# A fused conv, attention and mixture-of-experts kernel: batches go depth first, with wider one-hots

### What is the reference?

```python
x = x + gamma * conv_attention(x)            # softmax over rows, per batch
t = tokens(x)                                # (8, 256, 192)
z = layernorm(t)
k, q, v = split(z @ kqv_w.T + kqv_b)         # 12 heads of 16
kp, qp = prm_exp(k, w), prm_exp(q, w)        # random features, per head
y = (qp @ (kp.T @ v)) / (qp @ kp.sum() + D_EPS)   # per batch and head
t = t + y @ proj_w.T + proj_b
z = layernorm(t)
gates = softmax(z @ gate_w + gate_b)         # 8 experts, the best 2 of each token, normalised
t = t + sum_e combine[:, e] * (gelu(z @ w1[e] + b1[e]) @ w2[e] + b2[e])
```

### Which lines change?

The list of steps is written out in full. y, yT, proj and the second norm of a batch stand in it between the kqv and feat of later chunks. Since the two norms' steps are now mixed, their counters go by the position in the list (NTH), z_done is one semaphore per norm, and the z buffers of the first norm lie apart. The GpSimd weight splits (half_down) are steps of the list. Groups for routing are batches 0-2, 3-5 and 6-7, formerly 0-1, 2-4 and 5-7. A pair of tiles gets its one-hots by two wide operations, formerly eight narrow ones. In the expert stage ScalarE splits the next block's rows after its fourth hidden tile, formerly after the sixth, and VectorE's part likewise stands before its third low part.

```diff
-GROUPS = ((0, 2), (2, 5), (5, 8))
+GROUPS = ((0, 3), (3, 6), (6, 8))
...
+ORDER = """
+qkv.0 qkv.1 qkv.2 qkv.3 vT.0 scores.0 norm.0 scores.1 betaT.0 betaT_copy.0 norm.1 scores.2 betaT.1 attn.0
+betaT_copy.1 norm.2 scores.3 betaT.2 attn.1 betaT_copy.2 norm.3 scores.4 betaT.3 attn.2 betaT_copy.3 norm.4
+scores.5 betaT.4 attn.3 attn_copy.0 betaT_copy.4 norm.5 scores.6 betaT.5 attn.4 betaT_copy.5 norm.6 attnT.0
+scores.7 attn.5 betaT.6 norm.7 t0.0 stats0.0 t0.1 z0.0 stats0.1 betaT.7 betaT_copy.6 betaT_copy.7 t0.2 attn.6
+zT0.0 stats0.2 attn.7 z0.1 attn_copy.1 lo0.0 z0.2 zT0.1 lo0.1 warm.0 attnT.1 zT0.2 t0.3 stats0.3 t0.4 z0.3 lo0.2
+t0.5 kqv.0 stats0.4 zT0.3 stats0.5 t0.6 stats0.6 t0.7 z0.4 lo0.3 feat.0 proj_bias.0 kv.0 z0.5 kqv.1 proj_bias.1
+proj_bias.2 y.0 zT0.4 stats0.7 z0.6 kv.1 lo0.4 feat.1 zT0.5 yT.0 zT0.6 lo0.5 kv.2 y.1 proj.0 expert_weights.0
+z0.7 kv.3 lo0.6 stats1.0 y.2 yT.1 y.3 z1.0 proj_bias.3 proj.1 yT.2 zT0.7 stats1.1 z1.1 lo0.7 yT.3 kqv.2 proj.2
+stats1.2 feat.2 zT1.0 lo1.0 kqv.3 kv.4 proj.3 proj_bias.4 kv.5 y.4 feat.3 zT1.1 yT.4 y.5 proj_bias.5 lo1.1 z1.2
+proj.4 stats1.3 zT1.2 yT.5 kv.6 gate.0 stats1.4 proj_bias.6 lo1.2 z1.3 gate.1 y.6 zT1.3 lo1.3 kv.7 proj.5 gate.2
+stats1.5 yT.6 route.0 y.7 z1.4 proj.6 pos.0 pos.1 stats1.6 pos.2 z1.5 zT1.4 yT.7 zT1.5 slots.0 hots.0 hots.1
+hots.2 proj_bias.7 lo1.4 proj.7 lo1.5 z1.6 expert_weights.1 half_down4.0 stats1.7 gate.3 gate.4 gate.5 route.1
+zT1.6 inv.0 z1.7 zT1.7 half_down4.1 lo1.6 pos.3 pos.4 pos.5 lo1.7 slots.1 hots.3 gate.6 gate.7 hots.4 inv.1
+half_down5.0 route.2 inv.2 inv.3 pos.6 pos.7 half_down5.1 half_down6.0 hots.5 slots.2 inv.4 hots.6 inv.5 hots.7
+inv.6 inv.7 places.0 half_down6.1 turn.0 b2.0 b2.2 b2.4 b2.6 b2.1 b2.3 b2.5 b2.7
+"""
...
+def ordinals(order):
+
+    seen, got = {}, {}
+    for step, i in order:
+        got[step, i] = seen.get(step, 0)
+        seen[step] = got[step, i] + 1
+    return got
...
-                    pool.wait_ge(mean_done, 2 * (m + 1))
+                    nth = NTH[step, i]
+                    pool.wait_ge(mean_done, 2 * (nth + 1))
                     nc.gpsimd.tensor_scalar(pair(var_eps[:, ln], u), pair(mean_var[:, ln], u)[:, :, 1],
                                             LN_EPS, None, ALU.add).then_inc(eps_done, 1)
...
-                    if ln and u >= 2:
-                        half_down(D_EARLY + u // 2, u % 2)
+                elif step == "half_down":
+                    half_down(*i)
...
-                    dve.wait_ge(rstd_done, u + 1)
+                    dve.wait_ge(rstd_done, NTH["stats", i] + 1)
...
-                    link(nc.vector.tensor_tensor(place[:, tt], pos_bank[:, 2 * lo * E:2 * hi * E].rearrange("p (t e) -> p t e", e=E),
-                                                 number("base").unsqueeze(1).broadcast_to([P, n, E]), ALU.add))
                     if hi == BATCH:
                         link(nc.vector.tensor_scalar(held_i[:], pos_bank[:, TT * E:(TT + 1) * E], float(P - 1), None, ALU.add))
                     for r in range(2):
-                        nc.vector.scalar_tensor_tensor(out=place_2[:, tt, r], in0=rank[:, tt], scalar=float(r), in1=place[:, tt],
+                        nc.vector.scalar_tensor_tensor(out=place_2[:, tt, r], in0=rank[:, tt], scalar=float(r),
+                                                       in1=pos_bank[:, 2 * lo * E:2 * hi * E].rearrange("p (t e) -> p t e", e=E),
+                                                       op0=ALU.is_equal, op1=ALU.mult).then_inc(places_read, 1)
+                        nc.vector.scalar_tensor_tensor(out=token_at[:, tt, r], in0=rank[:, tt], scalar=float(r),
+                                                       in1=number("token")[:, tt].unsqueeze(2).broadcast_to([P, n, E]),
                                                        op0=ALU.is_equal, op1=ALU.mult).then_inc(top, 1)
                     chain[0] += 2
                     dve.wait_ge(top, chain[0])
+                    dve.wait_ge(places_read, 2 * (i + 1))
                     link(nc.vector.tensor_reduce(code_f[:, tt], place_2[:, tt], AX.X, ALU.add))
                     link(nc.vector.tensor_copy(code[:, tt], code_f[:, tt]))
                     nc.vector.tensor_scalar(parts[:, 0, tt], code[:, tt], P - 1, None, ALU.bitwise_and).then_inc(top, 1)
                     chain[0] += 1
                     link(nc.vector.tensor_scalar(parts[:, 1, tt], code[:, tt], 7, None, ALU.logical_shift_right))
                     link(nc.vector.tensor_copy(parts_f[:, :, tt], parts[:, :, tt]))
+                    link(nc.vector.tensor_tensor(block_hot[:, tt], count_sb[:, 0:TT].unsqueeze(1).unsqueeze(1).broadcast_to([P, n, 2, TT]),
+                                                 parts_f[:, 1, tt].unsqueeze(3).broadcast_to([P, n, 2, TT]), ALU.is_equal))
                 elif step == "hots":
                     if i >= BATCH // 2:
                         dve.wait_ge(inv_filled, i - BATCH // 2 + 1)
-                    for t in (2 * i, 2 * i + 1):
-                        for r in range(2):
-                            nc.vector.tensor_scalar(in_lane[:, t % (TT // 2), r], count_sb[:], parts_f[:, 0, t, r:r + 1], None,
-                                                    ALU.is_equal).then_inc(in_lane_done, 1)
-                            nc.vector.tensor_scalar(in_block[:, t % (TT // 2), r], count_sb[:], parts_f[:, 1, t, r:r + 1],
-                                                    number("token")[:, t:t + 1], ALU.is_equal, ALU.mult).then_inc(in_lane_done, 1)
+                    at, four = 2 * i % (TT // 2), "p t r x -> p (t r) x"
+                    nc.vector.tensor_tensor(in_lane[:, at:at + 2].rearrange(four), count_sb[:].unsqueeze(1).broadcast_to([P, 4, P]),
+                                            pair(parts_f[:, 0], i).rearrange("p t r -> p (t r)").unsqueeze(2).broadcast_to([P, 4, P]),
+                                            ALU.is_equal).then_inc(in_lane_done, 1)
+                    nc.vector.tensor_tensor(in_block[:, at:at + 2].rearrange(four).rearrange("p a (e b) -> p a e b", e=E),
+                                            pair(token_at, i).rearrange(four).unsqueeze(3).broadcast_to([P, 4, E, TT]),
+                                            pair(block_hot, i).rearrange(four).unsqueeze(2).broadcast_to([P, 4, E, TT]),
+                                            ALU.mult).then_inc(in_lane_done, 1)
...
                     for m in range(KT):
                         gelu_tile(j, m)
-                        if m == 2 and j:
-                            pass
-                    if j + 1 < NT:
-                        split_rows(j + 1)
+                        if m == 3 and j + 1 < NT:
+                            split_rows(j + 1)
...
-            def low_hidden(j):
-
-                for p in range(3):
+            def low_hidden(j, parts):
+
+                for p in parts:
...
             for j in range(NT + 1):
                 if j < NT:
-                    low_hidden(j)
+                    low_hidden(j, (0, 1))
                 if j + 1 < NT:
                     low_rows(j + 1)
+                if j < NT:
+                    low_hidden(j, (2,))
                 if j:
                     whole_out(j - 1)
```

More of the change, by code:

```diff
@@ L75, in number_columns @@
     out, at = {}, 0
-    for name, n in (("token", TT), ("base", E), ("one_more", E), ("pick", 3 * E), ("block", 1), ("half", NH), ("pad", NH)):
+    for name, n in (("token", TT), ("one_more", E), ("pick", 3 * E), ("block", 1), ("half", NH), ("pad", NH)):
         out[name] = slice(at, at + n)
@@ L87 @@
 LAST_WARM = 14
-def schedule():
[L96 to L170, removed]
-    return out
@@ new lines @@
+"""
+def schedule():
+    out = []
+    for word in ORDER.split():
+        step, i = word.split(".")
+        if step[:-1] in ("stats", "z", "zT", "lo") and step[-1] in "01":
+            out.append((step[:-1], (int(step[-1]), int(i))))
+        elif step[:-1] == "half_down":
+            out.append(("half_down", (int(step[-1]), int(i))))
+        else:
+            out.append((step, int(i)))
+    return out
+def ordinals(order):
[4 more added lines that the diff above has]
+    return got
@@ L193, in conv_attn_moe_kernel @@
     order = schedule()
+    NTH = ordinals(order)
+    READ = {}
+    for n, key in enumerate(order):
+        READ[key] = len([1 for step, _ in order[:n] if step == "slots"])
     JOB = {}
@@ L235, in conv_attn_moe_kernel @@
         t_tok = own.tile("t_tok", [TT, C])
-        z_tok = own.tile("z_tok", [Z_RING, 2, C])
+        z_tok1 = own.tile("z_tok1", [Z_RING, 2, C])
         bn6 = own.tile("bn6", [2, TT, 6])
@@ L254, in conv_attn_moe_kernel @@
         combine = own.tile("combine", [TT, E])
-        place = own.tile("place", [TT, E])
         place_2 = own.tile("place_2", [TT, 2, E])
@@ L259, in conv_attn_moe_kernel @@
         parts = own.tile("parts", [2, TT, 2], I32)
-        parts_f = own.tile("parts_f", [2, TT, 2])
+        parts_f = own.tile("parts_f", [2, TT, 2], F16)
```

(65 more changed lines are left out.)

### Where does the old version spend its time?

The page is one execution under the profiler, slowest core; times in us unless marked ns, Lnnn a source line. Parts: engine busy times, 40 slices in busy tenths (PEclk is TensorE's granted clock), DMA queues, the critical chain, the costliest instruction groups (busy, mean ns, idle before and its releaser), DMA issues.

```text
span 465.2 us, 6902 instructions
## 1 busy us (share of the span) xinstructions
PE 383.9 (83%) x2282; PEld 311.9 (67%) x2282; DVE 236.9 (51%) x619; ACT 197.9 (43%) x516; POOL 212.3 (46%) x208
## 2 busy tenths in 40 slices
PE   8978879799999997656333479899898989989975
PEld 5744435387877675434321379899898989989935
DVE  0158887778533256545679423544444444444302
ACT  1025544244332233112100157676867767668502
POOL 0267778625610058134200633555756466653430
PEclk9568999899999999555555568999999999999996
DMA  6989886200110015020100785677776777774338
GB/s 157 257 288 337 289 312 235 103 1 0 45 59 1 0 47 147 24 75 23 26 0 4 256 310 195 160 256 220 197 240 179 235 207 225 241 176 119 36 48 248
DMA packets 34746, 69.51 MB, mean 149 GB/s; under 512 B 10208, under 2 KB 26296, under 8 KB 30744
## 3 DMA queue, kind: packets, MB, share of 16 engines
q1 hardware_dynamic: 25208, 55.38, 36.2%
q0 software_dynamic: 8352, 12.65, 12.7%
q10 hardware_dynamic: 1152, 1.05, 0.7%
HBM read 49.99 MB, written 19.07 MB: 148 GB/s over the span
## 4 chain that ended last, share of the span: by engine, by line
PE 39%; DMA 18%; DVE 16%; issue 8%; POOL 4%; ACT 2%; SPq 0%; POOLq 0%; DVEq 0%; ACTq 0%
DMA acc_dram<-y_out,token_rows 15%; PE bank L1240 14%; DVE scores_e L1002 3%; POOL acc_dram L782 3%; PE bank L1517 3%; PE bank L1412 2%; PE bank L1411 2%; PE bank L1383 2%; PE bank L1297 2%; DVE in_block L1139 2%; PE bank L1518 1%; DVE in_lane L1137 1%; DMA rows_in<-z_dram,token_rows 1%; PE bank L1392 1%; PE bank L1328 1%
## 5 line engine op out<-in xcount | busy, mean ns | idle before, releaser
L1240 PE MATMUL bank<-gz_hi,u_ring 128*128 128x256 f32 (+1 forms) x414 | 86.7, 291 | 12.6 <-issue 8.5
L782 POOL DMA_INDIRECT acc_dram<-y_out,token_rows x39 | 63.2, 1621 | 58.5 <-DMA acc_dram<-y_out,token_rows 49.9
L1208 DVE TENSOR_TENSOR h_lo<-h_f,h_hi 128x512 fp32r<-128x512 f32 (+1 forms) x69 | 42.3, 614 | 83.7 <-ACT h_f L915 83.7
L1240 PEld LDWEIGHTS bank<-gz_hi,u_ring 128*128 128x128 f32 x414 | 72.3, 200 | 14.5 <-issue 14.4
L914 ACT ACTIVATE h_hi<-bank,u_ring 128x256 fp32r<-128x256 f32 (+1 forms) x138 | 63.5, 460 | 30.0 <-PE bank L1240 29.9
L1240 PE MATMUL bank<-gz_lo,u_ring 128*128 128x256 f32 (+1 forms) x276 | 74.7, 289 | 0.0
L1517 PE MATMUL bank<-d_all,h_hi 128*128 x234 | 70.0, 365 | 0.0
L771 POOL DMA_INDIRECT rows_in<-z_dram,token_rows x39 | 39.4, 1011 | 60.9 <-DVE token_rows L1180 34.6
L915 ACT ACTIVATE h_f<-bank,u_ring 128x256 f32<-128x256 f32 (+1 forms) x138 | 64.0, 464 | 0.0
L1518 PE MATMUL bank<-d_all,h_lo 128*128 x234 | 58.8, 251 | 0.0
L1240 PEld LDWEIGHTS bank<-gz_lo,u_ring 128*128 128x128 f32 x276 | 55.2, 200 | 0.0
(11 more groups left out here) (208 smaller groups left out, 798.1 us busy)
## 6 DMA issues: line engine op xcount, KB each, us to landing
u_ring<-u_dram SPq DMA_DIRECT2D x23, 1155.0 KB, 5.4
u_dram<-u_split SPq DMA_DIRECT2D x8, 1155.0 KB, 5.2
w_raw<-in_w_dram SPq DMA_DIRECT2D x8, 768.0 KB, 6.8
w_raw<-in_w_dram POOLq DMA_DIRECT2D x6, 576.0 KB, 4.2
t_tok<-in_x_tok_dram SPq DMA_DIRECT2D x1, 1536.0 KB, 8.8
z_dram<-z_tok SPq DMA_DIRECT2D x8, 192.0 KB, 2.0
acc_dram<-t_tok SPq DMA_DIRECT2D x8, 192.0 KB, 5.3
w_raw<-in_w_dram SPq DMA_DIRECT2D x2, 576.0 KB, 8.5
```

Source lines behind the costliest of these rows:

```text
L782: nc.gpsimd.indirect_dma_start(acc_dram, bass.IndirectOffsetOnAxis(ap=token_rows[:, h:h + 1], axis=0), y_out[:, 2 * (j % 2) + k], None, co ...
L1208: nc.vector.tensor_tensor(h_lo[j % 2][:, two, 0:w], h_f[:, q % 3, :, 0:w], h_hi[j % 2][:, two, 0:w].bitcast(F32), ALU.subtract).then_inc(h ...
L1240: ins = mm(dst, a, b, start=(k == 0), stop=(k == len(terms) - 1))
```

### How long did it take before?

| | us |
|---|---|
| median of 3 runs | 470.28 |
| lowest, highest | 464.06, 470.31 |
| profiled execution | 467.02 |
| its span | 465.2 |

### What did the forecast say?

TensorE was taken to run out of work, not speed, between 180 and 232 us. 24 + 4.5 + 0.5 = 29 us, about 27 after a little lost to in-order engines, gave 443 us from 470.3, range 430 to 457.

### Faster or slower?

| | before | after |
|---|---|---|
| median, us (runs) | 468.34 (4) | 437.36 (4) |
| lowest, highest | 464.06, 470.31 | 435.53, 442.50 |
| profiled execution | 467.02 | 435.53 |
| its span | 465.2 | 433.7 |

A forecast was written before the change was run, and what follows sets the result against it.

The forecast's parts named there:

- The rows split at block four: Expert stage: splitting the next block's rows earlier moves work TensorE was not waiting for; counted as 0.
- The order: Routing stretch, 180 to 232 us: early batches' chains run between later chunks' products while TensorE is busy; 24 us gained.
- Wide one-hots and smaller groups: Behind the last gate: two wide operations a pair, three pairs left, 4.5 us less; routing two batches, not three, perhaps 0.5.
- The way to the slower side: Chunk products stop behind late ScalarE, GpSimd or VectorE: eight stops of 4 us, about 480 us; slower by over 2%: 0.03.

### Why the total came out as forecast while two of its steps missed

The forecast was 443 us, as 24 us from the order, 5 from one-hots and routing groups, 0 from the row split, less a little lost. Measured were 437.36 us after 468.34. About half of the gain came from a step that the sum had at zero. The order brought 10 us less than forecast and the split 13 to 15 more: that the total came out near the forecast is luck, two errors that cancelled.

**The cause of the outcome.** Two causes of about one size. The earlier place of the row split in the expert stage: alone on the kernel before, it gave 454.3 us against 469.5; in the kernel after, with the split put back to its old place, the time was 449.7 us against 437.4. And the order of the steps with its routing groups: 454.2 us without it and 437.4 with it.

**"The rows split at block four move work that TensorE was not waiting for: I count 0."** This step failed. It says that splitting the next block's rows after the fourth hidden tile, not the sixth, is worth nothing. Before the hidden products (the matmuls of the experts' first layer) the page of before showed 12.6 us of idle time of TensorE, 8.5 of them "issue". These 8.5 were six pauses of 1.42 us, each ending as VectorE's low part of the next rows, gz_lo, ended (330.08 to 330.76 us for the pause that ended at 330.87). The projection of a narrow block, 1.9 us, was shorter than the work on ScalarE and VectorE that stood ahead of the next block's rows. With both engines' halves moved the pauses went. ScalarE's half alone made the kernel slower (478.8 us, pauses of 1.90 us) since it pushed the last hidden tiles, and with them VectorE's third low part and the gz_lo behind it, back; VectorE's half alone made no difference (465.3 us, ratio 1.0016, pauses of 1.30 us). The stage became 13.4 us shorter (173.3 to 159.9). What of this is not in the six pauses is at the stage's start: before, the second block waited for 2.66 us and then ran its first 6 us at a granted clock of 0.50; after, it waited 1.49 us and ran at 1.00. How much of that the split brings for certain is open: with the split at its old place in the kernel after, the second block waited for 2.92 us, the clock did not fall, and the stage took 170.2 us.

**The order: 24 us forecast.** The new order puts y, projection and second norm of early batches between the products of later chunks, so that their chains run while TensorE is busy. The mechanism was right and the size was off: from the first chunk's products to the last gate the kernel took 128.2 us in place of 142.3, 14 us less. What the sum left out is VectorE: it has no term for how full that engine becomes, nor for durations that grow. VectorE was 56% busy in the late stretch before (29.09 of 52 us) and had become the bound after (40.69 of 44 us), and its operations on SBUF were held while GpSimd split expert weights beside them: one-hots of 0.68 us took 1.1 to 3.1, small operations of the ranks 1.2 to 1.4 in place of 0.2. With those weight splits on ScalarE and their subtraction left out (a kernel for timing only) the same stretch took 116.7 us, 25.6 less than before, and the kernel 426.6 us. So 24 us was about what the order had to give, and 11.5 us of it went into this waiting; a kernel that keeps the subtraction may get back less, which no run here shows. The Trainium skill, "SBUF — State Buffer", section "Who interferes with whom", says that a VectorE instruction with two SBUF inputs contends with a GpSimd instruction that reads SBUF, that one in a two-port mode contends with GpSimd, the later of the two standing still until the first is done, and that a reduction, or an operation with at most one SBUF input outside those modes, doesn't contend. The trace agrees: the one-hot in_lane, with two SBUF inputs, took 3.10 us beside a GpSimd subtraction, and z_lo, with one input in PSUM, 0.41 beside a GpSimd cast, as elsewhere. A comparison with one input (picked) was held as well, 1.42 us in place of 0.19; in which mode it ran no run here shows.

**Wide one-hots and smaller groups: 4.5 and 0.5 us forecast.** A pair of tiles gets its one-hots by two operations in place of eight, and the last routing group has two batches in place of three. The trace gives 3.5 us from the last gate to the token rows (19.6 to 16.1). Of that the wide operations with the old order gave 1.3 (18.3 us), and between nothing and 4 us in the kernel's time; the other 2.2 came with the new order and groups, which leave three pairs in place of five and a smaller last group. A wide pair takes 1.2 us and not 1.1, and the preparation of the block one-hots (0.36 us for a group of three batches) had been left out.

**The way to the slower side**, chunk products that stop behind late engines on in-order queues, did not come: between 95 and 183 us TensorE was busy for 88.00 of 88 us at full clock.

### What carries over to other kernels?

An engine that waits for "issue" in equal pauses at equal distances waits for something: look at the timeline around one pause, and count what stands ahead of the missing operand on each in-order queue, on the shortest variant of the block. An operand made on two engines in turn had to be moved up on both; one alone gained nothing (ratio 1.0016) or lost (1.0245). And when an order fills an engine that had slack, price its operations beside what GpSimd does at that time: durations from a quiet stretch are a lower bound.

### What did the runs show of the hardware that was not expected?

- A held VectorE operation is recorded as busy: a comparison of 128x48 elements took 0.19 us in one place and 1.42 in another. No gap shows it; durations of the same line, compared, do.
- All six recurring pauses of 1.90 us were followed by a fall to half clock: in the 4 us behind each the granted clock was between 0.57 and 0.69. Behind the pauses of 1.42 and 1.30 us it stayed 1.00. Single pauses at the stage's start went either way: after 2.66 us in the kernel before the clock was 0.50, after 2.92 and 2.79 us in two others it was 1.00. In these cycles half a microsecond more of waiting cost two.
- The stretch up to the last gate varied between kernels that have the same code there: 142.3 us in the kernel before and 148.2 in the kernel with the split alone, at granted clocks of 0.81 and 0.76. A difference of one trace in that stretch below some 6 us says little; the medians and the expert stage (159.9 to 160.8 us in four kernels that have the whole split) are steadier.
